# An eight-core spectral and attention kernel: PSUM splits 1024 columns wide, and another order of GpSimd's work

## The chip, the cores and the metric

The program runs on all 8 cores of one Trainium2 chip. Each core takes 8 of the 64 images, and nothing passes between cores. The metric is the device time in microseconds (us) of the slowest core. TensorE multiplies, ScalarE and VectorE read the products out of PSUM, GpSimd works on SBUF only, and the DMA queues bring weights in. Column by column the views call these engines PE, ACT, DVE, POOL and SP; PEld is TensorE's weight load.

## The reference, cut to what matters

```
h = lift(x, grid)                       # 1x1 convolution, 32 channels, 64x64 images
for i in range(4):                      # the layers
    x1 = irfft2(modes_i * rfft2(h))     # only 24 x 12 modes are kept
    x1 = relu(w1_i x1 + b1_i)           # 1x1 convolution over the channels
    h  = h + w2_i x1 + b2_i
h = q2(relu(q1 h + b))                  # the head: one value per pixel, so (64, 64, 64) tokens
h = h + retention(layernorm(h));  h = h + moe(layernorm(h))      # 8 experts, 2 chosen
h = h + relu_attention(layernorm(h)); h = h + moe2(layernorm(h))
```

## The kernel before

The Fourier transforms are matrix products with constant tables. A layer l (0 to 3) has two parts on each core. The first works on the few kept modes in fp32: `d_product`, `lift`, `transposes`, `mix`, `to_channels`, `w1_mix`. The second, called the pixel part here, goes through the images: `t_product` and `u_product` transform back, a ReLU follows, and `g_product` transforms the result forward along y for the next layer. The pixel part runs over eight units n = 0 to 7, each four output channels.

The pixel part multiplies in fp16, with each operand split into a high and a low half. For a unit n the split goes so. `u_product(l, n)` is 12 matmuls into two PSUM banks of 512 columns each, i = 0 and 1 in turn; even units use banks U0 and U1, odd units Q0 and Q1 (G0 and G1 in the last layer, `u_banks`). ScalarE then writes `r_h = relu(bank)` in fp16 (L891), and VectorE `r_l = max(bank, 0) - r_h` (L1023), one instruction for each bank. Beside them ScalarE and VectorE split the T product, which lies in a pair of banks held as one tensor, in one instruction of 1024 columns each (`t_h` L848, `t_l` L958). Four semaphores order it: `u_ps`, `r_high` and `r_low` count one for each bank, two for a unit; `t_high` and `t_low` one for each T product.

TensorE's order in a pixel part of layers 0 to 2 is u(0), t(1), u(1), g(0), u(2), t(2), g(1), u(3), g(2), u(4), t(3), g(3), u(5), g(4), u(6), g(5), u(7), g(6), g(7). `u_product(n)` waits at its start for `r_low` of unit n-2, since it writes the same banks, and before its last four matmuls for `t_low`. `g_product(n)` is 24 short matmuls, 12 on each half i: it waits for `r_high` of the half, and before its third matmul (the first that reads `r_l`) for `r_low` of the half. After g(7) come the first pieces of `q_product`, the head's sum over the layer before, which the next layer's first part uses to fill gaps (L662, 12 matmuls a unit), and then `d_product`. In layer 3 there is no `g_product`; `q_product(3, n-1)` stands where g(n-1) stood, and q(7) ends the part. Its matmuls wait for `r_high` of both halves, then for `r_low` of half 0 and of half 1.

GpSimd has one queue in program order. `g_split(l)` (L348) cuts the y spectra of units 0 to 5 into halves, from two SBUF buffers `g_full` that ScalarE fills (L901); ScalarE waits there for the split of two units earlier (`gp_low`). `q_split(l)` (L336) makes the head's table for layer l: three instructions over 2048 columns. `head_share(l)` (L355) adds two blocks of the head's sums, which ScalarE has copied out of the Q banks (`q_sum`, L883). Two counters join the queue to the rest: `q_rdy` before `q_product(l, 0)`, and `acc_rdy`, for which ScalarE and VectorE wait at the start of layers 2 and 3 and VectorE ahead of the head. After the layers GpSimd prepares the token stage's weights.

## Time and profile before

| | us |
|---|---|
| median of 3 runs | 284.94 (284.8 to 285.25) |
| the profiled execution | 287.88 |
| its span on the slowest core, core 6 | 285.9 |
| spans of the eight cores | 278.2 to 285.9 |
| TensorE, VectorE, ScalarE, GpSimd busy on core 6 | 271.3, 166.3, 127.2, 111.4 |

The span goes from the first to the last instruction of one core; the device time has 2.0 us more around it. All positions below are microseconds from the span's start on core 6. Matmuls are pipelined, so that their rows overlap and a block's length is read from one block's start to the next one's.

### The profile page before, as it was taken

To read this page: it belongs to the slowest core of one execution; us is meant where nothing else is said; L and a number is where in the kernel's file an instruction comes from.
4 is the path that set the end of the run, shared out by engine and by line. 5 is a ranking of instruction groups with operands and counts; after the bars stand their busy time and mean duration, and the time that the engine had idled before them with its cause. 6 is when DMAs were issued, how large, how long until landed. Compare 5 with 4: busy or idle time off the path is not lost.

```text
span 285.9 us, 7252 instructions; the slowest of 8 cores (278.2 to 285.9 us)
## 1 busy us (share of the span) xinstructions
PE 271.3 (95%) x3115; PEld 183.3 (64%) x3115; DVE 166.3 (58%) x371; ACT 127.2 (44%) x241; POOL 111.4 (39%) x95
## 2 busy tenths in 40 slices
PE   8999899999999999999999989999999988999892
PEld 4779855668876565779846648797544345466452
DVE  5072658755446567372556673537375476787784
ACT  2042657742346568241648661445254441370240
POOL 5000069699400699300009999930000012173113
PEclk9999999999999999999999999999999989799999
DMA  6999700000180000000710000000000000000000
GB/s 142 318 289 357 224 1 2 3 2 2 37 284 14 2 2 2 2 0 2 236 59 1 3 2 3 2 2 0 2 0 2 0 0 2 0 3 0 0 2 18
DMA packets 3365, 14.50 MB, mean 51 GB/s; under 512 B 905, under 2 KB 1094, under 8 KB 3206
## 3 DMA queue, kind: packets, MB, share of 16 engines
q1 hardware_dynamic: 3248, 13.94, 15.5%
q8 instruction: 25, 0.41, 0.6%
q10 hardware_dynamic: 86, 0.09, 0.1%
q14 instruction: 6, 0.05, 0.1%
HBM read 13.91 MB, written 0.13 MB: 49 GB/s over the span
## 4 chain that ended last, share of the span: by engine, by line
PE 76%; DVE 13%; POOL 4%; ACT 3%; issue 2%; DMA 1%; DVEq 0%; ACTq 0%; POOLq 0%
PE bank_q L637 14%; DVE y_split L1005 6%; PE bank_u L599 6%; PE bank_q L459 5%; PE bank_g L541 5%; PE bank_q L599 4%; PE bank_u L541 4%; PE bank_t L576 4%; PE bank_g L615 3%; PE bank_g L512 3%; PE bank_t L541 3%; PE bank_t L650 2%; PE bank_g L599 2%; DVE r_l L1023 2%; PE bank_u L512 2%
## 5 line engine op out<-in xcount | busy, mean ns | idle before, releaser
L341 POOL TENSOR_TENSOR q_full<-pack_rest,q_w_spread 128x2048 f32<-128x2048 f32 x4 | 14.8, 3710 | 87.3 <-PE bank_q L637 53.9
L1023 DVE SCALAR_TENSOR_TENSOR r_l<-bank_u,r_h 128x512 f16<-128x512 f32 x32 | 20.6, 686 | 22.7 <-ACT r_h L891 22.6
L409 POOL TENSOR_TENSOR s_block_diagonal<-s_block_diagonal,minus_half 128x2 f32<-128x2 f32 x8 | 5.6, 696 | 58.3 <-DVE s_block_diagonal L1071 58.3
L459 PE MATMUL bank_q<-zeros 128*128 128x512 f16 x75 | 25.3, 472 | 0.9 <-DVE zeros L950 0.9
L637 PE MATMUL bank_q<-r_h,q_h 64*128 64x512 f16 x128 | 25.8, 380 | 0.0
L637 PE MATMUL bank_q<-r_l,q_h 64*128 64x512 f16 x128 | 25.5, 376 | 0.0
L637 PE MATMUL bank_q<-r_h,q_l 64*128 64x512 f16 x128 | 25.5, 376 | 0.0
L891 ACT ACTIVATE r_h<-bank_u 128x512 f16<-128x512 f32 x32 | 17.4, 595 | 15.7 <-PE bank_u L599 15.7
L958 DVE TENSOR_TENSOR t_l<-bank_t,t_h 128x1024 f16<-128x1024 f32 x16 | 19.6, 1225 | 7.4 <-ACT t_h L848 5.7
L615 PEld LDWEIGHTS bank_g<-pack_half,r_h 128*128 128x128 f16 x384 | 16.1, 96 | 6.8 <-issue 3.8
L576 PEld LDWEIGHTS bank_t<-pack_half,y_split 112*128 112x128 f16 x256 | 14.4, 98 | 8.8 <-issue 6.4
L615 PE MATMUL bank_g<-pack_half,r_l 128*128 128x48 f16 x192 | 17.7, 183 | 1.8 <-DVE r_l L1023 1.3
L576 PE MATMUL bank_t<-pack_half,y_split 112*128 112x128 f16 x256 | 17.9, 220 | 1.4 <-DVE y_split L1005 1.4
L615 PE MATMUL bank_g<-pack_half,r_h 128*128 128x48 f16 x384 | 18.9, 183 | 0.2
L848 ACT ACTIVATE t_h<-bank_t 128x1024 f16<-128x1024 f32 x16 | 16.4, 1026 | 5.6 <-PE bank_t L576 5.6
L353 POOL TENSOR_TENSOR gs_l<-mode_products,gs_h 128x384 f16<-128x384 f32 x18 | 18.0, 1000 | 1.4
L1023 DVE SCALAR_TENSOR_TENSOR r_l<-bank_q,r_h 128x512 f16<-128x512 f32 x24 | 15.4, 683 | 4.2 <-ACT r_h L891 4.2
L615 PEld LDWEIGHTS bank_g<-pack_half,r_l 128*128 128x128 f16 x192 | 15.0, 96 | 2.6 <-DVE r_l L1023 2.5
L599 PE MATMUL bank_u<-t_h,pack_half 32*128 32x512 f16 x128 | 16.6, 377 | 0.0
L346 POOL TENSOR_TENSOR q_l<-q_full,q_h 128x2048 f16<-128x2048 f32 x4 | 16.3, 4080 | 0.3
L863 ACT ACTIVATE s_block_diagonal<-bank_t 32x384 f32<-32x384 f32 x16 | 7.7, 481 | 18.8 <-PE bank_t L523 18.6
L541 PE MATMUL bank_g<-mode_weights,s_block_diagonal 128*64 128x64 f32 x256 | 15.9, 279 | 0.0
(268 smaller groups left out, 621.8 us busy)
## 6 DMA issues: line engine op xcount, KB each, us to landing
mode_weights<-in_w_modes SPq DMA_DIRECT2D x12, 768.0 KB, 7.9
mode_weights<-in_split SPq DMA_DIRECT2D x1, 2024.0 KB, 11.2
pack_rest<-in_rest SPq DMA_DIRECT2D x1, 831.5 KB, 13.9
head_acc<-in_x_head SPq DMA_DIRECT2D x4, 128.0 KB, 12.3
pack_half<-in_half SPq DMA_DIRECT2D x1, 312.0 KB, 13.8
pack_token<-in_token SPq DMA_DIRECT2D x1, 298.0 KB, 17.4
pack_fwd<-in_fwd SPq DMA_DIRECT2D x1, 160.0 KB, 2.9
pack_first<-in_first SPq DMA_DIRECT2D x1, 134.0 KB, 3.1
```

What stands on the lines that cost most here:

```text
L353: P.tensor_tensor(y_spectrum(t, 1, n), t.g_full[n % 2], y_spectrum(t, 0, n), ALU.subtract).then_inc(gp_low, 1)
L459: mm(bank[:], t.zeros[:].broadcast_to((128, 128)), t.zeros[:].broadcast_to((128, COLS)), start=True, stop=True)
L541: last = mm(o[:, :, j], t.s_bd[:, g, j, :, 2 * x3 + p], t.modes[l % 2][:, g, j, 2 * x3 + p], start=True, stop=True)
L576: last = mm(T[:, 128 * b:128 * b + 128], t.ys[0:112, b, 8 * p:8 * p + 8].rearrange("p a n -> p (a n)"), c["inv_x_h" if i == 0 else "inv_x_ ...
L599: last = mm(u_banks(l, n)[i][:], c["inv_y_" + b][own, 128 * k:128 * k + 128], t.t1[a][own, n // 2 % 2, k], start=(step == 0), stop=(step = ...
L615: last = mm(o, t.r[a][:, n, i, 128 * q:128 * q + 128], c["fwd_y_" + b], start=(a == 0 and b == "h"), stop=(a == 1))
L637: last = mm(QB[h][:], t.q[b][half, l % 2, 2 * n + i].rearrange("p m y -> p (m y)"), t.r[a][half, n, i], start=(first and i == 0 and step = ...
L848: A(t.t1[0][:, n % 2].rearrange("p k (b x) -> p k b x", x=S), T[:].rearrange("p (b k x) -> p k b x", k=2, x=S), cp).then_inc(t_high, 1)
L891: A(t.r[0][:, n, h], u_banks(l, n)[h][:], ACT.Relu).then_inc(r_high, 1)
L958: V.tensor_tensor(t.t1[1][:, n % 2].rearrange("p k (b x) -> p k b x", x=S), T[:].rearrange("p (b k x) -> p k b x", k=2, x=S), t.t1[0][:, n ...
L1005: V.tensor_tensor(t.ys[LO:LO + ROW, b, :, 0:KY], W1_BANKS[b // 2][64 * (b % 2):64 * (b % 2) + ROW, 0:C * KY].rearrange("p (a n) -> p a n", ...
L1023: V.scalar_tensor_tensor(t.r[1][:, n, h], u_banks(l, n)[h][:], 0.0, t.r[0][:, n, h], ALU.max, ALU.subtract).then_inc(r_low, 1)
```

## The change

Four things change.

1. The six PSUM tensors u0, u1, g0, g1, q0, q1 become three of two banks each, U, G and Q. The old names are halves of them, so each product lies in a neighbouring pair of banks.
2. `r_h` and `r_l` of a unit are one instruction of 1024 columns each, in place of two of 512.
3. `u_ps`, `r_high` and `r_low` count one for each unit. TensorE therefore waits once, for the whole unit: `g_product` for all of `r_high` before its first matmul and for all of `r_low` before its third, and q(7) of layer 3 for all of `r_low` before its fifth.
4. GpSimd's order in layers 1 and 2 was `q_split(l + 1)`, `g_split(l)`, `head_share(l)`. It becomes `head_share(l)`, `g_split(l)`, `q_split(l + 1)`.

```diff
@@ -235,14 +235,14 @@
         t = allocate(nc, ctx, d)
         c = t.c
         T = ctx.enter_context(nc.psum_tensor("bank_t", [128, 2 * COLS], f32))
-        U0, U1, G0, G1, Q0, Q1 = (ctx.enter_context(nc.psum_tensor("bank_" + n, [128, COLS], f32)) for n in ("u0", "u1", "g0", "g1", "q0", "q1"))
-        T0, T1 = T[:, 0:COLS], T[:, COLS:2 * COLS]
-        LEFT, RIGHT = (T0, T1, U0[:]), (U1[:], G0[:], G1[:])
-        W1_BANKS = (T0, U1[:], T1, G0[:])
+        U, G, Q = (ctx.enter_context(nc.psum_tensor("bank_" + n, [128, 2 * COLS], f32)) for n in "ugq")
+        (T0, T1), (U0, U1), (G0, G1), (Q0, Q1) = ((x[:, 0:COLS], x[:, COLS:2 * COLS]) for x in (T, U, G, Q))
+        LEFT, RIGHT = (T0, T1, U0), (U1, G0, G1)
+        W1_BANKS = (T0, U1, T1, G0)
         MIX = (RIGHT, LEFT, RIGHT)
         TB, UB, GB, QB = (T0, T1), (U0, U1), (G0, G1), (Q0, Q1)
         FULL = ((0, 1, 4, 6, 7), (0, 1, 2, 3))
-        HID_BANKS, Y_BANKS = (T0, T1, U0[:]), (U1, G0, G1, Q1)
+        HID_BANKS, Y_BANKS = (T0, T1, U0), (U1, G0, G1, Q1)
         UNITS = L * OG
         SUMS = 5
 
@@ -285,8 +285,8 @@
         def u_banks(l, n):
 
             if n % 2 == 0:
-                return UB
-            return QB if l < L - 1 else GB
+                return U
+            return Q if l < L - 1 else G
 
         def experts_of(n):
 
@@ -372,12 +372,10 @@
                     pool.wait_ge(acc_img, h + 1)
                     P.tensor_tensor(v, v, t.g2[:, None, S * h:S * h + S].broadcast_to((128, B, S)), ALU.add).then_inc(acc_rdy, 1)
 
-                q_split(2)
-                g_split(1)
-                head_share(1)
-                q_split(3)
-                g_split(2)
-                head_share(2)
+                for l in range(1, L - 1):
+                    head_share(l)
+                    g_split(l)
+                    q_split(l + 1)
 
 
                 count = [0]
@@ -592,26 +590,25 @@
                         if step == 4:
                             pe.wait_ge(t_low, l * OG // 2 + n // 2 + 1)
                         for i in range(2):
-                            if step == 0 and n >= 2:
-
-                                pe.wait_ge(r_low, 2 * (l * OG + n - 2) + i + 1)
+                            if step == 0 and i == 0 and n >= 2:
+
+                                pe.wait_ge(r_low, l * OG + n - 1)
                             own = slice(32 * (2 * (n % 2) + i), 32 * (2 * (n % 2) + i) + 32)
-                            last = mm(u_banks(l, n)[i][:], c["inv_y_" + b][own, 128 * k:128 * k + 128], t.t1[a][own, n // 2 % 2, k], start=(step == 0), stop=(step == 5))
-                            if step == 5:
-                                last.then_inc(u_ps, 1)
+                            last = mm(u_banks(l, n)[:, COLS * i:COLS * i + COLS], c["inv_y_" + b][own, 128 * k:128 * k + 128], t.t1[a][own, n // 2 % 2, k], start=(step == 0), stop=(step == 5))
+                    last.then_inc(u_ps, 1)
 
                 def g_product(l, n):
 
                     if n >= 2:
 
                         pe.wait_ge(g_full, l * GP + n - 1)
+                    pe.wait_ge(r_high, l * OG + n + 1)
                     for i in range(2):
-                        pe.wait_ge(r_high, 2 * (l * OG + n) + i + 1)
                         for q in range(BQ):
                             o = GB[n % 2][:, 96 * q:96 * q + 96].rearrange("p (m o) -> p m o", o=O4)[:, :, O2 * i:O2 * i + O2]
                             for a, b in ((0, "h"), (0, "l"), (1, "h")):
-                                if a == 1 and q == 0:
-                                    pe.wait_ge(r_low, 2 * (l * OG + n) + i + 1)
+                                if a == 1 and q == 0 and i == 0:
+                                    pe.wait_ge(r_low, l * OG + n + 1)
                                 last = mm(o, t.r[a][:, n, i, 128 * q:128 * q + 128], c["fwd_y_" + b], start=(a == 0 and b == "h"), stop=(a == 1))
                     last.then_inc(g_ps, 1)
 
@@ -624,17 +621,17 @@
                     if l == 0 and n == 0:
                         pe.wait_ge(head_w, 2)
 
-                    pe.wait_ge(r_low, 2 * (l * OG + (n if l == L - 1 else OG - 1) + (0 if last_unit else 1)))
+                    pe.wait_ge(r_low, l * OG + (n if l == L - 1 else OG - 1) + (0 if last_unit else 1))
                     if last_unit:
 
-                        pe.wait_ge(r_high, 2 * UNITS)
+                        pe.wait_ge(r_high, UNITS)
                     for i in pairs:
                         for step, (a, b) in enumerate(((0, 0), (0, 1), (1, 0))):
                             if last_unit and a == 1:
-                                pe.wait_ge(r_low, 2 * (l * OG + n) + i + 1)
+                                pe.wait_ge(r_low, UNITS)
                             for h in range(2):
                                 half = slice(64 * h, 64 * h + 64)
-                                last = mm(QB[h][:], t.q[b][half, l % 2, 2 * n + i].rearrange("p m y -> p (m y)"), t.r[a][half, n, i],
+                                last = mm(QB[h], t.q[b][half, l % 2, 2 * n + i].rearrange("p m y -> p (m y)"), t.r[a][half, n, i],
                                           start=(first and i == 0 and step == 0), stop=(final and i == 1 and step == 2))
                     if 1 in pairs:
                         last.then_inc(q_ps, 1)
@@ -844,7 +841,7 @@
                     act.wait_ge(t_ps, n + 1)
                     if n >= 2:
 
-                        act.wait_ge(u_ps, 4 * (n - 2) + 4)
+                        act.wait_ge(u_ps, 2 * (n - 1))
                     A(t.t1[0][:, n % 2].rearrange("p k (b x) -> p k b x", x=S), T[:].rearrange("p (b k x) -> p k b x", k=2, x=S), cp).then_inc(t_high, 1)
 
                 for l in range(L):
@@ -880,15 +877,14 @@
 
                         act.wait_ge(q_ps, l * OG)
                         for h in range(2):
-                            A(t.q_sum[:, h], QB[h][:], cp).then_inc(q_out, 1)
+                            A(t.q_sum[:, h], QB[h], cp).then_inc(q_out, 1)
                     for n in range(OG + 1):
                         if n < OG:
-                            for h in range(2):
-                                act.wait_ge(u_ps, 2 * (l * OG + n) + h + 1)
-                                if l > 0 and h == 0:
-
-                                    act.wait_ge(q_ps, (l - 1) * OG + n + 1)
-                                A(t.r[0][:, n, h], u_banks(l, n)[h][:], ACT.Relu).then_inc(r_high, 1)
+                            act.wait_ge(u_ps, l * OG + n + 1)
+                            if l > 0:
+
+                                act.wait_ge(q_ps, (l - 1) * OG + n + 1)
+                            A(t.r[0][:, n].rearrange("p i n -> p (i n)"), u_banks(l, n)[:], ACT.Relu).then_inc(r_high, 1)
                         if n % 2 == 0 and n // 2 + 1 < OG // 2:
                             t_high_part(l, n // 2 + 1)
                         if n >= 1 and l < L - 1:
@@ -1018,9 +1014,9 @@
                         V.tensor_tensor(t.wvo_l[0:64], G0[0:64, 0:D], t.wvo_h[0:64], ALU.subtract).then_inc(wvo_sb, 1)
                     for n in range(OG + 1):
                         if n < OG:
-                            for h in range(2):
-                                dve.wait_ge(r_high, 2 * (l * OG + n) + h + 1)
-                                V.scalar_tensor_tensor(t.r[1][:, n, h], u_banks(l, n)[h][:], 0.0, t.r[0][:, n, h], ALU.max, ALU.subtract).then_inc(r_low, 1)
+                            dve.wait_ge(r_high, l * OG + n + 1)
+                            V.scalar_tensor_tensor(t.r[1][:, n].rearrange("p i n -> p (i n)"), u_banks(l, n)[:], 0.0, t.r[0][:, n].rearrange("p i n -> p (i n)"),
+                                                   ALU.max, ALU.subtract).then_inc(r_low, 1)
                         if n % 2 == 0 and n // 2 + 1 < OG // 2:
                             t_low_part(l, n // 2 + 1)
                         if n - 1 >= GP and l < L - 1:
```

GpSimd's queue at the start of layer 1, as a piece of the difference. `gs_h` and `gs_l` are `g_split`, `head_acc` with `d_spectrum` is `head_share`, and the three rows over 2048 columns are `q_split`:

```order
 L373 TENSOR_TENSOR head_acc<-head_acc,grid_part 128x512
-L341 TENSOR_TENSOR q_full<-pack_rest,q_w_spread 128x2048
-L344 CAST q_h<-q_full 128x2048
-L346 TENSOR_TENSOR q_l<-q_full,q_h 128x2048
+L359 TENSOR_TENSOR head_acc<-head_acc,d_spectrum 128x512 x2
 L351 CAST gs_h<-mode_products 128x96x4
 L353 TENSOR_TENSOR gs_l<-mode_products,gs_h 128x96x4
```

The table of `q_split(2)` no longer stands in front of the twelve instructions of `g_split(1)`; the two additions of `head_share(1)` do. The same queue at the end of layer 1 and the start of layer 2:

```order
 L353 TENSOR_TENSOR gs_l<-mode_products,gs_h 128x96x4
-L359 TENSOR_TENSOR head_acc<-head_acc,d_spectrum 128x512 x2
 L341 TENSOR_TENSOR q_full<-pack_rest,q_w_spread 128x2048
 L344 CAST q_h<-q_full 128x2048
 L346 TENSOR_TENSOR q_l<-q_full,q_h 128x2048
+L359 TENSOR_TENSOR head_acc<-head_acc,d_spectrum 128x512 x2
 L351 CAST gs_h<-mode_products 128x96x4
 L353 TENSOR_TENSOR gs_l<-mode_products,gs_h 128x96x4
```

`head_share(1)` has left its place behind `g_split(1)`. The three table rows are `q_split(3)` before and `q_split(2)` now, and `head_share(2)` has come in front of `g_split(2)`.

VectorE at the end of the pixel part of layer 0, units 5 to 7, before:

```order
L958 TENSOR_TENSOR t1_l<-bank_t,t1_h 128x1024 [waits t_high]
L1023 SCALAR_TENSOR_TENSOR r_l<-bank_q0,r_h 128x512 [waits r_high]
L1023 SCALAR_TENSOR_TENSOR r_l<-bank_q1,r_h 128x512 [waits r_high]
L1023 SCALAR_TENSOR_TENSOR r_l<-bank_u0,r_h 128x512 [waits r_high]
L1023 SCALAR_TENSOR_TENSOR r_l<-bank_u1,r_h 128x512 [waits r_high]
L1023 SCALAR_TENSOR_TENSOR r_l<-bank_q0,r_h 128x512 [waits r_high]
L1023 SCALAR_TENSOR_TENSOR r_l<-bank_q1,r_h 128x512 [waits r_high]
L1028 SCALAR_TENSOR_TENSOR gs_l<-bank_g0,gs_h 128x96x4 [waits g_high]
L1028 SCALAR_TENSOR_TENSOR gs_l<-bank_g1,gs_h 128x96x4 [waits g_high]
```

and with the change:

```order
L954 TENSOR_TENSOR t1_l<-bank_t,t1_h 128x1024 [waits t_high]
L1018 SCALAR_TENSOR_TENSOR r_l<-bank_q,r_h 128x1024 [waits r_high]
L1018 SCALAR_TENSOR_TENSOR r_l<-bank_u,r_h 128x1024 [waits r_high]
L1018 SCALAR_TENSOR_TENSOR r_l<-bank_q,r_h 128x1024 [waits r_high]
L1024 SCALAR_TENSOR_TENSOR gs_l<-bank_g,gs_h 128x96x4 [waits g_high] x2
```

A pair of instructions of 512 columns has become one of 1024, and nothing else has moved on this engine.

TensorE in g(7) of layer 0, before:

```order
L615 MATMUL bank_g<-pack_half,r_h 128x24x2 [waits r_high,g_copied]
L615 MATMUL bank_g<-pack_half,r_h 128x24x2
L615 MATMUL bank_g<-pack_half,r_l 128x24x2 [waits r_low]
L615 MATMUL bank_g<-pack_half,r_h 128x24x2 x2
L615 MATMUL bank_g<-pack_half,r_l 128x24x2
L615 MATMUL bank_g<-pack_half,r_h 128x24x2 x2
L615 MATMUL bank_g<-pack_half,r_l 128x24x2
L615 MATMUL bank_g<-pack_half,r_h 128x24x2 x2
L615 MATMUL bank_g<-pack_half,r_l 128x24x2
L615 MATMUL bank_g<-pack_half,r_h 128x24x2 [waits r_high]
L615 MATMUL bank_g<-pack_half,r_h 128x24x2
L615 MATMUL bank_g<-pack_half,r_l 128x24x2 [waits r_low]
```

and with the change:

```order
L612 MATMUL bank_g<-pack_half,r_h 128x24x2 [waits r_high,g_copied]
L612 MATMUL bank_g<-pack_half,r_h 128x24x2
L612 MATMUL bank_g<-pack_half,r_l 128x24x2 [waits r_low]
L612 MATMUL bank_g<-pack_half,r_h 128x24x2 x2
L612 MATMUL bank_g<-pack_half,r_l 128x24x2
L612 MATMUL bank_g<-pack_half,r_h 128x24x2 x2
L612 MATMUL bank_g<-pack_half,r_l 128x24x2
L612 MATMUL bank_g<-pack_half,r_h 128x24x2 x2
L612 MATMUL bank_g<-pack_half,r_l 128x24x2
L612 MATMUL bank_g<-pack_half,r_h 128x24x2 x2
L612 MATMUL bank_g<-pack_half,r_l 128x24x2
L612 MATMUL bank_g<-pack_half,r_h 128x24x2 x2
```

The ninth and tenth of these rows had waits of their own for the second half; now all waits stand at the first and the third matmul, and the rest of the product follows without one.

## Rows read from the trace of the kernel before

**Rows 1.** The waits: who waited for whom, us in total, times, longest.

```profile
PE bank_g L615 <- DVE r_l L1023: 1.3, 3, 0.4
ACT mode_products L901 <- POOL gs_l L353: 3.4, 2, 1.8
```

**Rows 2.** Busy time of stretches: bounds, length, engines (instructions), PEclk granted, DMA share, GB/s.

```profile
40.70:61.36 20.66, 20.04 (x338) 12.17 (x340) 15.08 (x22) 14.19 (x26) 17.28 (x16) 1.00 0.01 3
95.22:115.96 20.74, 20.12 (x338) 12.21 (x340) 14.26 (x20) 15.14 (x28) 19.89 (x17) 1.00 0.01 2
149.83:170.84 21.01, 20.26 (x338) 12.13 (x340) 14.25 (x20) 15.18 (x28) 20.10 (x17) 1.00 0.01 3
204.95:230.30 25.35, 25.34 (x241) 10.69 (x240) 13.89 (x19) 11.51 (x19) 0.00 (x0) 1.00 0.00 1
230.00:235.00 5.00, 3.95 (x25) 2.52 (x22) 3.71 (x17) 2.89 (x6) 0.78 (x2) 0.83 0.00 0
```

**Rows 3.** Groups of instructions by form: busy us, mean ns; idle before them.

```profile
L1023 DVE SCALAR_TENSOR_TENSOR r_l<-bank_u,r_h 128x512 f16<-128x512 f32 x32 | 20.6, 686 | 22.7 <-ACT r_h L891 22.6
L958 DVE TENSOR_TENSOR t_l<-bank_t,t_h 128x1024 f16<-128x1024 f32 x16 | 19.6, 1225 | 7.4 <-ACT t_h L848 5.7
L891 ACT ACTIVATE r_h<-bank_u 128x512 f16<-128x512 f32 x32 | 17.4, 595 | 15.7 <-PE bank_u L599 15.7
L848 ACT ACTIVATE t_h<-bank_t 128x1024 f16<-128x1024 f32 x16 | 16.4, 1026 | 5.6 <-PE bank_t L576 5.6
```

**Rows 4.** The chain that ended last, layer 1: start us, us, blocks of TensorE.

```profile
106.23 1.00 PE bank_t L576 x16
...
109.23 0.71 PE bank_g L615 x24
109.94 1.40 PE bank_u L599 x12
111.34 0.79 PE bank_g L615 x24
```

**Rows 5.** Timeline of TensorE, end of layer 1: start us, us, instruction [idle before].

```profile
111.27 0.22 PE L615 MATMUL bank_g<-pack_half,r_h 128*128 128x48 f16 x2
...
112.94 0.59 PE L599 MATMUL bank_q<-t_l,pack_half 32*128 32x512 f16 x4
...
114.94 0.20 PE L615 MATMUL bank_g<-pack_half,r_l 128*128 128x48 f16 x1 [0.43 <-DVE r_l L1023]
...
115.54 0.20 PE L615 MATMUL bank_g<-pack_half,r_l 128*128 128x48 f16 x1
...
115.89 0.39 PE L637 MATMUL bank_q<-r_h,q_h 64*128 64x512 f16 x2
```

**Rows 6.** Timeline of ScalarE in the pixel part of layer 1.

```profile
106.81 0.49 ACT L901 ACTIVATE mode_products<-bank_g 128x384 f32<-128x384 f32 x1 [1.57 <-POOL gs_l L353]
...
113.56 1.08 ACT L891 ACTIVATE r_h<-bank_q 128x512 f16<-128x512 f32 x2 [0.72 <-PE bank_q L599]
```

**Rows 7.** Timeline of VectorE, the last unit of layer 1.

```profile
114.19 1.29 DVE L1023 SCALAR_TENSOR_TENSOR r_l<-bank_q,r_h 128x512 f16<-128x512 f32 x2 [0.90 <-ACT r_h L891]
```

**Rows 8.** Timeline of GpSimd: layer 1, and its first token instruction.

```profile
95.37 3.71 POOL L341 TENSOR_TENSOR q_full<-pack_rest,q_w_spread 128x2048 f32<-128x2048 f32 x1 [20.91 <-PE bank_q L637]
...
105.13 0.51 POOL L351 CAST gs_h<-mode_products 128x384 f16<-128x384 f32 x1
...
114.45 2.50 POOL L359 TENSOR_TENSOR head_acc<-head_acc,d_spectrum 128x512 f32<-128x512 f32 x2
...
233.87 0.70 POOL L409 TENSOR_TENSOR s_block_diagonal<-s_block_diagonal,minus_half 128x2 f32<-128x2 f32 x1 [45.64 <-DVE s_block_diagonal L1071]
```

**Rows 9.** Timeline of TensorE, u(7) and q(7) of layer 3.

```profile
226.96 0.59 PE L599 MATMUL bank_g<-t_l,pack_half 32*128 32x512 f16 x4
...
229.25 0.39 PE L637 MATMUL bank_q<-r_l,q_h 64*128 64x512 f16 x2
```

More of the change, by code:

```diff
@@ L458, in keep_warm @@
                     for _ in range(count):
-                        mm(bank[:], t.zeros[:].broadcast_to((128, 128)), t.zeros[:].broadcast_to((128, COLS)), start=True, stop=True)
+                        mm(bank, t.zeros[:].broadcast_to((128, 128)), t.zeros[:].broadcast_to((128, COLS)), start=True, stop=True)
                 pe.wait_ge(warm, 1)
```

## The prediction

> **What bounds the kernel now.** I read the waits first, then the busy time of the four pixel parts, the timelines of their last units, and the groups by form for the prices. TensorE sets the pace of the pixel parts: it is busy 20.04 of 20.66 us in layer 0 and 25.34 of 25.35 us in layer 3, at a granted clock of 1.00, which is the 2.4 GHz level, while VectorE is busy 15.08 and 13.89 us and ScalarE less [rows 2]. In all of it TensorE waits 1.3 us for `r_l`, three times [rows 1]: once at the end of each of layers 0 to 2, where only g(7) is left. There VectorE's second half of `r_l` ends at 114.19 + 1.29 = 115.48 [rows 7], and its matmul starts at 115.54 [rows 5]. Everything after hangs on that point. The second limit is GpSimd in layers 1 and 2: the head's table takes 95.37 to 105.13 [rows 8], ScalarE waits 3.4 us in two waits for the split behind it [rows 1, 6], and these parts last 20.74 and 21.01 us against 20.66 in layer 0 [rows 2].
>
> So the change lengthens instructions that end a chain, on engines that are not full, and shortens a wait that only just reaches TensorE.
>
> **The wide splits, price of one.** No wide `r_h` or `r_l` is in this trace, but `t_h` and `t_l` have the same 1024 columns, read the same kind of bank pair and write the same type: 1026 and 1225 ns, against 595 and 686 ns for 512 columns [rows 3]. I take 1.03 and 1.225. The bounds are 0.60 and 0.69 us, if a second bank were free, and two narrow ones back to back, 1.08 and 1.29 [rows 6, 7]; I take the `t` rows, nearest in shape. ScalarE saves 0.05 and VectorE 0.065 us per unit, 1.6 and 2.1 us over 32 units, all in engines with idle time. What counts is the time from the last matmul of u(n) to the first matmul on `r_l`.
>
> Before, from rows of u(7), layer 1: the last matmul ends at 112.94 + 0.59 = 113.53 and ScalarE starts at 113.56, 0.03 later [rows 5, 6]. Its first half ends at 114.15, VectorE starts at 114.19, and the first `r_l` matmul runs at 114.94 [rows 5, 7]: 1.41 us for half 0, and 115.54 - 113.53 = 2.01 us for half 1. Now it is 0.03 + 1.03 + 0.03 + 1.225 + 0.06 = 2.37 us for the whole unit, since VectorE can start only when all of `r_h` is there. The overlap of the halves is lost.
>
> The Trainium skill (Perfetto Trace Analysis, Optimizing Scalar/DVE Operations) says of such a case that grouping raises throughput if the engine is saturated, and that breaking instructions up can finish work sooner where the engine is not saturated but holds up another. By its second half the change is a loss, as in the sum below; by its first half it would be a gain, a rival below.
>
> **Tail of layers 0 to 2.** g(7) runs two of its 24 matmuls, then waits until 113.53 + 2.37 = 115.90. The other 22 take what a product takes less its first two, 0.71 - 0.05 = 0.66 us [rows 4], so the next block starts at 116.55 in place of 115.89 [rows 5]: +0.66 us. Behind it twelve matmuls of `q_product` need nothing new, and ScalarE's and VectorE's last splits of g(7) shift with it, so nothing absorbs the delay.
>
> **Middle of layers 0 to 2.** From the last matmul of u(5) to the third of g(5) lie g(4) and u(6), 0.71 + 1.40 [rows 4]; measured, u(5) ends at 109.23 [rows 4] and g(5) starts at 111.27 [rows 5], so `r_l` is due 2.04 + 0.05 = 2.09 us after the end. It comes after 2.37: a new stall of 0.28 us. g(6) stands 0.28 later for the same reason and is due at 2.37: no second stall. For g(1) to g(4) a t product, 0.9 to 1.0 us [rows 4], lies in the way, and the slack is 0.6 us or more; for g(0), t(1) and u(1) give 1.0 + 1.40 - 0.01 = 2.39, a slack of 0.02. u(n+2) reuses the banks 3.7 us after u(n), and `t_l`, queued behind the later `r_l`, is due another 0.87 us on, so both keep about 1 us. That holds if ScalarE is not late, which is the next part.
>
> **GpSimd.** With the table behind `g_split`, the sums come first: two additions of 1.25 us [rows 8], from about 96.0 (the copies follow the same product that freed the table at 95.37 [rows 8]) to 98.5. The first `g_full` cannot be there before u(0), t(1), u(1) and g(0) are through, 95.22 + 1.40 + 1.00 + 1.40 + 0.71 = 99.7 [rows 2, 4], so GpSimd is free in time and ScalarE's wait ends. The gain is what layers 1 and 2 lie above layer 0, which has no such wait: 0.08 + 0.35 = 0.43 us [rows 2]; in layer 1 it is g(5), which lasts 0.79 in place of 0.71 us [rows 4]. Bounds: 0 and, if layer 0 hides a share of its own, twice that. The moved table (9.8 us) now ends near 124 in layer 1 and is wanted in layer 3; the one of layer 2 ends near 180 and is wanted by q(0) of layer 3, past 207. Beside the first part of a layer such a table does no harm: one runs there after layer 0, none after layer 1, and the first parts last 95.22 - 61.36 = 33.86 and 149.83 - 115.96 = 33.87 us [rows 2]. The later table pushes the preparation of the token weights by some 7 us, covered by the 45.6 us in which GpSimd idles before 233.87 [rows 8]. `acc_rdy` is reached earlier than before. The narrower semaphores, the joined tensors and the fewer waits cost nothing: u(n)'s two banks end within 0.1 us of each other, and the banks are the same in number.
>
> **Tail of layer 3.** u(7) ends at 226.96 + 0.59 = 227.55, the first `r_l` matmuls of q(7) ran at 229.25 [rows 9], unhindered. Now they start at 227.55 + 2.37 = 229.92: +0.67 us, and the head waits for them. q(0) has a slack of 0.02 us like g(0); the other q(n) have a further product between.
>
> **Sum.** 3 x (0.66 + 0.28) + 0.67 - 0.43 = 3.06 us. On the profiled execution that is 287.88 + 3.06 = 290.9 (span 285.9 to 289.0). That execution stands 2.94 us above the median of the runs; no term of the sum depends on what it spends there, so the same difference on the median gives 284.94 + 3.06 = 288.0 us.
>
> **Rivals.** A measurement of this kernel can tell about 0.2% from no change, 0.57 us.
> - *Forecast*, 288.0: chance 0.60.
> - *The tight places open too.* g(0), g(6) and q(0) have 0.02 us or none to spare. If the latency is 0.1 longer than my 2.37, each stalls 0.1 and each tail is 0.1 longer: 0.3 + 0.1 per layer 0 to 2, 0.2 in layer 3, +1.4 at most, taken at half: 288.7. Chance 0.12.
> - *The middle stall doesn't come*, because the latency is 0.1 to 0.3 shorter or the units drift apart: less 3 x 0.28, 287.2. Chance 0.13. For it: the margin is 0.28 in a latency of five terms. Against: each term is a row.
> - *GpSimd's order brings nothing* (the change does not do what it is for): layer 1 loses 0.08 only, and if ScalarE's wait was hidden all along the term is 0: 288.4. Chance 0.03.
> - *The clock.* g(7) leaves TensorE idle some 1.5 us instead of about 1. In 230 to 235, busy 3.95 of 5, the granted clock was 0.83, a part of it at 1.2 GHz; in layer 2, idle 0.75 of 21, it stayed 1.00 [rows 2]. If each tail cost 5 us at 0.83, 3 x 0.85 = 2.6 more: 290.6. Chance 0.05.
> - *Hidden delays*: what layers 0 to 2 lose is caught up in the first part that follows, and only layer 3's 0.67 and the gain are left: 285.2, within 0.2%. Against it: `d_product` follows `q_product` with no gap, and the fp32 part is a chain. Chance 0.04.
> - *Grouping pays*, the other side: if ScalarE and VectorE set the pace inside the parts, the 2.1 us that VectorE saves come off, and with GpSimd's gain it is 284.94 - 2.1 - 0.4 = 282.4. It decides where TensorE waits in the middle of a part; it waits only at the ends [rows 1], and VectorE is idle a quarter of the time [rows 2]. Chance 0.03.
>
> By the page named above a VectorE instruction on PSUM costs about 125 ns of access; an estimate by that figure would put the saving at 32 x 0.125 = 4.0 us, where the rows here give 2.1.
>
> **Numbers.** 288.0 is the likeliest. The first four cases lie within 287.2 to 288.7; with 0.4 us for measurement and the cores' spread the range is 286.8 to 289.1, which leaves out clock, hidden delays and grouping, 0.12. Faster by over 0.2%: 0.03. Within it: 0.04. Slower: 0.93.
>
> **What would show it.** A wide `r_h` near 1.03 and `r_l` near 1.22 us. The wait of g(7) for `r_l` as one of 1.2 to 1.6 us, three times, with the next block 0.66 later after u(7)'s end; a wait of 0.2 to 0.3 us at g(5) in layers 0 to 2; one of about 0.67 inside q(7) of layer 3. No wait of ScalarE for GpSimd in the pixel parts of layers 1 and 2, and the parts of layers 0, 1 and 2 of one length, near 21.6 us; layer 3 near 26.0. Wrong it would be if VectorE's wide instruction were under 0.9 us, if TensorE's stalls were caught up before the next pixel part, or if the clock fell behind the tails.

## The result and the profile after

| | before | after |
|---|---|---|
| median, us | 285.1 (4 runs, 284.8 to 287.95) | 293.3 (4 runs, 293.1 to 293.44) |
| the profiled execution | 287.88 | 293.1 |
| its span on the slowest core | 285.9 | 291.3 (core 4) |
| spans of the eight cores, mean | 278.2 to 285.9, 282.6 | 285.9 to 291.3, 287.9 |

The ratio is 1.0264, 95% interval 1.0199 to 1.033: slower, as forecast, but by 8.2 us against the shown median and not by 3.06. It lies outside the range of 286.8 to 289.1. Since the time is that of the slowest of eight cores, and the medians of the kernel before went from 285.1 to 287.15 between sets of runs, the mean span over all cores and runs stands beside the ratio below. In a second set (the run e5_changed_again) the medians stand 6.3 us apart (285.76 and 292.1), and the mean span rose by 7.1 us. Ratios and mean spans leave out the few runs in which one die was slower, at a lower clock.

The page of the changed kernel, its head and its clock in 40 slices:

```profile
span 291.3 us, 7188 instructions; the slowest of 8 cores (285.9 to 291.3 us)
PE 272.8 (94%) x3115; PEld 184.2 (63%) x3115; DVE 163.9 (56%) x339; ACT 126.6 (43%) x209; POOL 111.9 (38%) x95
PEclk9999999999999999799999999999999977999997
```

VectorE did save its 2.4 us (166.3 to 163.9), and it bought nothing. There is a new 7 in the 17th slice, which is the end of layer 1. In the token stage two 7 stand side by side; the page of the kernel before has 8, 9 and 7 there, so the clock falls in that stage without the change as well. The groups of instructions, with busy time, mean ns and idle time before them:

```profile
L1018 DVE SCALAR_TENSOR_TENSOR r_l<-bank_u,r_h 128x1024 f16<-128x1024 f32 x16 | 19.6, 1225 | 25.0 <-ACT r_h L887 25.0
L887 ACT ACTIVATE r_h<-bank_u 128x1024 f16<-128x1024 f32 x16 | 16.4, 1025 | 18.5 <-PE bank_u L597 18.5
```

These are the prices taken from the `t` rows, 1.03 and 1.225 us [rows 3]. The stretches of the four pixel parts on core 4, in the columns of [rows 2]:

```profile
40.41:62.04 21.63, 20.04 (x339) 12.16 (x340) 14.39 (x14) 13.95 (x18) 18.22 (x16) 1.00 0.01 3
95.96:117.77 21.81, 20.22 (x338) 12.31 (x340) 13.65 (x12) 15.03 (x20) 14.03 (x15) 0.99 0.01 2
153.03:174.66 21.63, 20.04 (x339) 12.16 (x340) 13.65 (x12) 15.03 (x20) 13.84 (x15) 1.00 0.01 2
```

Against 20.66, 20.74 and 21.01 they are 0.97, 0.89 and 0.62 us longer, not counting the 0.18 that the clock takes inside the second. TensorE is busy 20.04 us in the first as before: all that was added is waiting. The chain that ended last, end of layer 1 on core 4 (start us, us, what):

```profile
107.97 0.60 PE bank_g L612 x24
108.57 1.42 PE bank_q L597 x12
...
110.02 1.03 ACT r_h L887
...
111.07 1.24 DVE r_l L1018
...
112.36 0.72 PE bank_g L612 x22
113.08 1.42 PE bank_q L597 x12
...
114.52 1.03 ACT r_h L887
...
115.58 1.24 DVE r_l L1018
...
116.86 0.91 PE bank_g L612 x22
117.77 0.54 PE bank_q L634
```

Two stalls per layer now end the chain, where one did. The first is the middle stall: u(5) ends at 109.99 and g(5) goes on at 112.36, 2.37 us later. (The chain names both odd units by `bank_q`.) The second is the tail, 2.36 us from 114.50 to 116.86. So far this is the forecast. What comes behind the tail is not. TensorE at that point, first by the timeline (start us, us, instruction, idle before it), then by short stretches, whose figure before the last two is the granted clock:

```profile
115.69 0.21 PE L612 MATMUL bank_g<-pack_half,r_h 128*128 128x48 f16 x2 [0.50 <-ACT r_h L887]
116.86 0.20 PE L612 MATMUL bank_g<-pack_half,r_l 128*128 128x48 f16 x1 [0.96 <-DVE r_l L1018]
...
117.70 0.61 PE L634 MATMUL bank_q<-r_h,q_h 64*128 64x512 f16 x2
118.10 0.64 PE L634 MATMUL bank_q<-r_h,q_l 64*128 64x512 f16 x2
```
```profile
113.00:115.00 2.00, 2.00 (x39) 1.09 (x36) 1.22 (x1) 1.09 (x3) 1.32 (x3) 1.00 0.03 8
115.00:117.00 2.00, 0.54 (x16) 0.35 (x11) 1.42 (x2) 0.93 (x2) 2.00 (x2) 1.00 0.00 0
117.00:119.00 2.00, 2.00 (x30) 1.12 (x29) 0.82 (x2) 0.49 (x1) 1.94 (x2) 0.54 0.00 0
117.20:120.50 3.30, 3.30 (x30) 1.31 (x26) 0.62 (x2) 0.49 (x1) 3.23 (x2) 0.50 0.00 0
119.00:121.00 2.00, 2.00 (x21) 0.89 (x18) 0.00 (x0) 0.00 (x0) 1.92 (x2) 0.61 0.00 0
121.00:123.00 2.00, 2.00 (x51) 2.00 (x49) 0.23 (x1) 0.49 (x1) 2.00 (x1) 1.00 0.04 8
```

TensorE is busy 0.54 of 2 us, and then the granted clock drops, just as work is there again: from 117.2 to 120.5 it is 0.50, the 1.2 GHz level. A pair of matmuls of `q_product` takes 0.61 to 0.64 us in place of 0.39 [rows 5], and the block of twelve 2.67 in place of 1.40. Now TensorE waits twice in g(7), 0.50 + 0.96 = 1.46 us. Before, its longest wait there was 0.43 us [rows 5], and with two short ones beside it TensorE was idle 0.62 us of the same tail, on core 6 of the kernel before:

```profile
113.50:115.90 2.40, 1.78 (x52) 1.45 (x50) 1.71 (x3) 1.47 (x3) 2.40 (x3) 1.00 0.00 0
```

**How often.** A fall shows as a block of `q_product` behind g(7) of 2.0 to 2.7 us in place of 1.40. In the profiled execution of the changed kernel, 10 of the 24 tails (three on each of eight cores) have one, at least one on every core; in that of the kernel before, none. Each costs about 1.6 us until the next pixel part: from the start of layer 1's part to that of layer 2's, 57.03 to 57.09 us on the four cores that lost the clock there, and 55.47 on the four that didn't.

**The last layer.** The end of layer 3 and the head, same chain:

```profile
231.54 1.03 ACT r_h L887
...
232.59 1.24 DVE r_l L1018
...
233.88 1.06 PE bank_q L634 x8
...
235.97 3.01 PE bank_u L717 x16
```

Layer 3 takes 26.19 us in place of 25.35: 0.70 at the tail (231.51 to 233.88 is 2.37 again) and 0.14 at q(0). The first token product then takes 3.01 us. It was 1.94 on each core of the kernel before whose chain runs through it; after, it is 2.02 to 3.01 on all eight, mean 2.40.

**The sum, by the cores' means.** From the first pixel product of layer 0 to that of layer 3 the cores took 164.27 us before and 168.68 after, +4.41: 0.97 + 0.89 + 0.62 = 2.48 of stalls, and 1.93 behind the tails that lost their clock (10 falls on 8 cores at 1.6 us make 2.0). From layer 3's start to the end they took 80.23 and 82.15, +1.92: 0.84 of stalls, 1.08 in the token stage. Stalls, less GpSimd's gain, are 3.32 us in all; what is left is the clock, 3.0 us here. The spans differ by 5.3 and not by 6.3, because in this execution the pixel part of layer 0 happened to start 1.1 us earlier after than before.

### The profile page after: what moved, and what is told of

Its sections match the earlier page's. It is cut to its first block, busy times and chain, and to the rows that moved or that the text cites. A ratio compares the mean times of both kernels' runs of the same rounds, so it can differ in the third digit from the quotient of the medians.

```text
span 291.3 us, 7188 instructions; the slowest of 8 cores (285.9 to 291.3 us)
## 1 busy us (share of the span) xinstructions
PE 272.8 (94%) x3115; PEld 184.2 (63%) x3115; DVE 163.9 (56%) x339; ACT 126.6 (43%) x209; POOL 111.9 (38%) x95
## 4 chain that ended last, share of the span: by engine, by line
PE 79%; DVE 14%; ACT 4%; issue 1%; POOL 1%; DVEq 0%
PE bank_q L634 14%; PE bank_u L597 6%; DVE y_split L1001 6%; PE bank_q L597 6%; PE bank_q L457 5%; PE bank_g L539 5%; PE bank_t L574 5%; PE bank_g L612 4%; PE bank_u L539 4%; PE bank_g L510 3%; DVE r_l L1018 3%; PE bank_t L539 3%; ACT r_h L887 2%; PE bank_t L647 2%; PE bank_g L597 2%; PE bank_u L510 2%
## 5 line engine op out<-in xcount | busy, mean ns | idle before, releaser
L1018 DVE SCALAR_TENSOR_TENSOR r_l<-bank_u,r_h 128x1024 f16<-128x1024 f32 x16 | 19.6, 1225 | 25.0 <-ACT r_h L887 25.0
L634 PE MATMUL bank_q<-r_l,q_h 64*128 64x512 f16 x128 | 26.1, 384 | 0.5 <-DVE r_l L1018 0.5
L457 PE MATMUL bank_q<-zeros 128*128 128x512 f16 x75 | 24.4, 457 | 0.9 <-DVE zeros L946 0.9
L359 POOL TENSOR_TENSOR head_acc<-head_acc,d_spectrum 128x512 f32<-128x512 f32 x4 | 5.0, 1264 | 51.2 <-ACT d_spectrum L880 51.2
L887 ACT ACTIVATE r_h<-bank_u 128x1024 f16<-128x1024 f32 x16 | 16.4, 1025 | 18.5 <-PE bank_u L597 18.5
L1018 DVE SCALAR_TENSOR_TENSOR r_l<-bank_q,r_h 128x1024 f16<-128x1024 f32 x12 | 14.7, 1225 | 7.5 <-ACT r_h L887 7.4
```

What stands on the lines that cost most here:

```text
L457: mm(bank, t.zeros[:].broadcast_to((128, 128)), t.zeros[:].broadcast_to((128, COLS)), start=True, stop=True)
L634: last = mm(QB[h], t.q[b][half, l % 2, 2 * n + i].rearrange("p m y -> p (m y)"), t.r[a][half, n, i], start=(first and i == 0 and step == 0 ...
L887: A(t.r[0][:, n].rearrange("p i n -> p (i n)"), u_banks(l, n)[:], ACT.Relu).then_inc(r_high, 1)
L1018: V.scalar_tensor_tensor(t.r[1][:, n].rearrange("p i n -> p (i n)"), u_banks(l, n)[:], 0.0, t.r[0][:, n].rearrange("p i n -> p (i n)"), AL ...
```

## The experiments

**GpSimd's order and the wide splits apart.** The changed kernel with the old order (e1_wide_only), and the kernel before with the new order (e2_order_only; again as e9_order_again in another set). The edit, in e1 from + to -, in e2 and e9 from - to +:

```diff
-                q_split(2)
-                g_split(1)
-                head_share(1)
-                q_split(3)
-                g_split(2)
-                head_share(2)
+                for l in range(1, L - 1):
+                    head_share(l)
+                    g_split(l)
+                    q_split(l + 1)
```

> The wide splits and the joined PSUM tensors of the change, with GpSimd's old order (q_split, g_split, head_share in layers 1 and 2). Theory A (stalls plus clock): the stalls of the tails and of g(5) are here as in the changed kernel, the longer wait of g(7) lets the granted clock fall behind a tail on each core, and GpSimd's 0.4 us, or more because ScalarE is now later, is lost on top: 1.0 to 2 us above the changed kernel's 293.3, so 294.3 to 295.5. Theory B (GpSimd's order is what costs the unexplained 5 us, through the head sums or the moved table beside the first parts): near 288.4, the stalls alone.

> The kernel before with GpSimd's new order alone (head_share, g_split, q_split in layers 1 and 2), narrow splits. Theory A: ScalarE's wait for the split goes, 0.4 us faster than before, 284.5 to 284.8, and the granted clock at the ends of layers 0 to 2 stays 1.00. Theory B: slower by up to 5 us, near 290, with the clock falling in the layers.

> GpSimd's new order alone with narrow splits, once more, since its interval (0.9945 to 1.0001 of before) just reaches 1. The pixel parts of layers 0 to 2 last 20.66 us each, which is 0.43 us less in all than before. Theory A: 0.997 to 0.999 of before, an interval that leaves 1 out or just touches it. If the gain was chance, 1.000.

Measured: the wide splits alone 291.76 us, ratio 1.0211 (1.0164 to 1.0259), mean span +6.5 us. The order alone 286.52 us, ratio 0.9973 (0.9945 to 1.0001), mean span -0.8; again 286.26 us, 0.997 (0.9932 to 1.0008), mean span -0.5. In e1 the falls are there, behind 9 of 24 tails, and a row of the waits that e2 has no longer:

```profile
ACT mode_products L899 <- POOL gs_l L353: 3.2, 2, 1.6
```

In e2 the part of each of layers 0 to 2 lasts 20.66 us; the first and last blocks of layer 0's, on core 1 (the part ends where the x12 block of `q_product` starts):

```profile
38.35 1.40 PE bank_u L597 x12
...
59.01 1.40 PE bank_q L635 x12
```

So the order is worth the forecast 0.43 us in the trace (0.08 in layer 1, 0.35 in layer 2), just under what the times can show, and the loss comes with what e1 has and e2 has not, the wide splits with their coarser waits and the joined tensors. On the median of 285.1 us e1's ratio is 291.1 us: neither theory's figure. Theory A's falls are there, but e1 is not slower than the changed kernel, as theory A had it. With wide splits the order is worth 0.36 us in the trace: the parts of layers 1 and 2 last 21.80 us each in e1 and 21.62 in the changed kernel where the clock holds. In the layers' stretch it is 168.9 us in e1, with 9 falls, against 168.7 with 10 (means of the cores).

**The wide splits with TensorE kept busy.** The changed kernel with six matmuls on zeros ahead of g(7), in the gap of layers 0 to 2. They write a bank that is free there, and take nothing away.

```diff
                     if l < L - 1:
+                        keep_warm(6, T0)
                         g_product(l, OG - 1)
```

> The changed kernel with six matmuls on zeros (128x512, into the T bank, which is free there) ahead of g(7) in layers 0 to 2, 1.3 us of work inside a wait of about 1.7 us. Theory A: the granted clock stays 1.00 behind the tails, the stalls stay as long as they are; the 1.4 to 1.6 us per fall comes back: 293.3 less 1.5 to 3, so 290.3 to 291.8, and less if the token stage's clock also changes. Rival C (the clock has no part; the median's 5 us beyond the forecast come from something else in the layers): no change, 293.3, or slower by what the six matmuls add.

Measured: 290.41 us, ratio 1.013 (1.0089 to 1.0171), mean span +3.4 us where the changed kernel has +7.1 (ratio 1.0241, below) and e1, in the same set, +6.5. The tail of layer 1 on core 4, timeline and stretches:

```profile
112.89 1.47 PE L457 MATMUL bank_t<-zeros 128*128 128x512 f16 x6
114.19 0.21 PE L612 MATMUL bank_g<-pack_half,r_h 128*128 128x48 f16 x2
114.72 0.20 PE L612 MATMUL bank_g<-pack_half,r_l 128*128 128x48 f16 x1 [0.31 <-DVE r_l L1019]
...
115.37 0.39 PE L634 MATMUL bank_q<-r_h,q_h 64*128 64x512 f16 x2
```
```profile
113.00:115.00 2.00, 1.69 (x21) 0.88 (x18) 1.57 (x2) 0.78 (x2) 2.00 (x2) 1.00 0.00 0
115.00:117.00 2.00, 2.00 (x36) 1.06 (x33) 0.68 (x2) 0.49 (x1) 1.94 (x2) 1.00 0.00 0
```

`r_l` comes as late as without the filler, the parts are 21.62 us each, and none of the 24 tails loses its clock. The layers' stretch is 166.82 us, 2.55 above the kernel before, which is the stalls alone. Useless work made the kernel some 3 us faster; rival C is out. This is the run that shows the cause in the layers, since against the changed kernel only the matmuls in the idle time differ. The token stage gained 1.1 us with it, for which no reason is shown (see the end of the next section).

**The last unit alone.** Which of the wide units does it? In e4 only unit 7 of each layer goes back to halves; in e6 only unit 7 is wide. e5 is the changed kernel once more, for the same set as e6. The edit is a list of the units split by halves, and counts that follow it (shortened). It also lets ScalarE ask for `q_ps` before `u_ps`, and in layers 1 and 2 ScalarE then starts its splits some 0.05 us later; this holds for e8 and e10 too.

```diff
+        NARROW = (7,)               # e4;  tuple(range(7)) in e6
+        ups = lambda u, i=1: sum(2 if v % OG in NARROW else 1 for v in range(u)) + (i + 1 if u % OG in NARROW else 1)
...
-                            act.wait_ge(u_ps, l * OG + n + 1)
+                            for h in range(2 if n in NARROW else 1):
+                                act.wait_ge(u_ps, ups(l * OG + n, h))
```

> The changed kernel, but unit 7 of every layer is split as before, in two instructions of 512 columns with a semaphore count for each half; units 0 to 6 stay wide. Theory A: the tails of layers 0 to 2 return to their old length (less 0.66 us each), q(7) of layer 3 too (less 0.7), and with the shorter idle of TensorE the clock no longer falls there; left are g(5)'s 0.28 us three times, q(0)'s 0.1, less GpSimd's 0.4: 284.9 + 0.5 to 0.9 = 285.4 to 285.8. Rival C: only 2.7 us less than 293.3, so near 290.6.

> The reverse of the run with a narrow last unit: GpSimd's new order, units 0 to 6 split by halves as before, and only unit 7 of each layer in one instruction of 1024 columns. Theory A: no stall at g(5), but the whole tails, 3 x 0.66 + 0.70 = 2.7 us, less GpSimd's 0.4 to 0.8, and the clock falls behind a tail as in the changed kernel, 2.5 to 3 us more on the mean span: mean span 4 to 5 us above before. Rival D (what makes the clock fall is the whole pixel part being thinner, its stalls and wide instructions together, not the one idle stretch of the tail): the clock keeps at 1.00 there, and it is 2 us above before.

> The changed kernel as it is, to have it on one chip with the others and with many runs of the kernel before beside it. With the kernel before at a median near 287 on this chip, 2.0 to 2.4% above it, 292.5 to 293.5; the mean span of all cores 6 us above that of before, 3.1 to 3.3 of it stalls and 2.5 to 3 the clock behind the tails.

Measured: e4 287.58 us, ratio 1.0026 (0.9997 to 1.0054), mean span +1.1; e6 290.87 us, 1.0197 (1.0162 to 1.0232), +5.4; e5 292.1 us, 1.0241 (1.0215 to 1.0267), +7.1. The tail of layer 1 in e4 on core 0, then that of layer 0 in e6 on core 4, by the chain:

```profile
109.69 0.72 PE bank_g L616 x22
110.42 1.44 PE bank_q L599 x12
...
111.91 0.61 ACT r_h L893
...
112.54 1.30 DVE r_l L1028 x2
...
113.88 0.42 PE bank_g L616 x10
114.31 1.40 PE bank_q L638 x12
```
```profile
54.09 1.03 ACT r_h L895
55.15 1.24 DVE r_l L1030
56.43 1.02 PE bank_g L616 x22
57.46 2.64 PE bank_q L638 x12
```

With unit 7 in halves the tail is as in the kernel before, no tail loses its clock, and the middle stall is what is left: layer 0's part is 20.95 us, 0.29 above 20.66. The parts of layers 1 and 2 last 21.13; of the 0.18 us more, about 0.11 is that later start of ScalarE at units 5 and 7, and 0.05 lies at g(0). On the median of 285.1 the ratio is 285.8 us, as theory A had it. With unit 7 alone wide there is no middle stall and the falls are all there, 10 of 24, as in e5. The last unit alone makes the falls of the layers; the other seven aren't needed. Rival D is out, and the mean span rose by more than the 4 to 5 us forecast. e5's median lies a little under its expectation, with a kernel before at 285.76 and not near 287, and its ratio a little over.

**Halves, but one wait for both.** e8 keeps the narrow instructions and only lets TensorE wait for the whole unit, as the change does. The lines taken out are those of e4.

```diff
+        NARROW = (0, 1, 2, 3, 4, 5, 6, 7)
-                            pe.wait_ge(r_high, ups(l * OG + n, i))
+                            pe.wait_ge(r_high, ups(l * OG + n, 1))
-                                    pe.wait_ge(r_low, ups(l * OG + n, i))
+                                    pe.wait_ge(r_low, ups(l * OG + n, 1))
-                                pe.wait_ge(r_low, ups(UNITS - 1, i))
+                                pe.wait_ge(r_low, ups(UNITS - 1, 1))
```

> GpSimd's new order, joined PSUM tensors, every unit split by halves in instructions of 512 columns, but TensorE waits as in the changed kernel: for both halves of r_high ahead of g(n), for both of r_low before its third matmul, and in q(7) of layer 3 for both of r_low. Only the waits are coarse. Theory A: each tail is 2.01 - 1.74 = 0.3 us longer than before and q(7) 0.3 us; no stall at g(5), since 2.01 is under the 2.09 that are there; in all 3 x 0.3 + 0.3 - 0.4 to 0.8 = 0.4 to 0.8 us above before if the clock stays, and up to 2.8 us more on the mean span if a tail that is 0.3 us longer is enough to let it fall.

Measured: 288.99 us, ratio 1.0115 (1.007 to 1.0161), mean span +2.4 us. Layer 1's tail on core 4:

```profile
109.84 0.21 PE L616 MATMUL bank_g<-pack_half,r_h 128*128 128x48 f16 x2 [0.62 <-ACT r_h L893]
110.58 0.20 PE L616 MATMUL bank_g<-pack_half,r_l 128*128 128x48 f16 x1 [0.54 <-DVE r_l L1028]
...
111.24 0.61 PE L638 MATMUL bank_q<-r_h,q_h 64*128 64x512 f16 x2
```

The waits sum to 1.16 us, between the 0.62 before and the 1.46 of the changed kernel, and so is the number of falls, 4 of 24. Coarser waits alone cost 0.3 us per part (20.96 us in layer 0) and a part of the clock; the lost overlap of the halves is the rest.

**What TensorE gains from filler in the kernel before.** e7 is e2 with four zero matmuls ahead of each g(7) and four behind q(7) of layer 3:

```diff
                     if l < L - 1:
+                        keep_warm(4, T0)
                         g_product(l, OG - 1)
                 q_product(L - 1, OG - 1)
+                keep_warm(4, T0)
```

> Narrow splits and GpSimd's new order, as in the run of that order alone, with four matmuls on zeros ahead of g(7) in layers 0 to 2 and four more between q(7) of layer 3 and the head, in waits of TensorE that are about 1 us long each. Theory A: the clock does not fall behind the narrow tails, so the fills there bring nothing; those ahead of the head may delay the fall of the clock in the token stage (230 to 242). Between no change against GpSimd's order alone (0.997 of before) and 1.5 us less. If the fills are longer than the waits, up to 0.5 us more.

Measured: 285.9 us, ratio 0.9976 (0.9943 to 1.0009), mean span -0.6 us: no more than the order alone. Where the clock holds, filler brings nothing.

**A version that keeps what is good.** e10 is the changed kernel with units 0, 5 and 7 in halves (`NARROW = (0, 5, 7)`), those that have no slack, and the other five wide.

> The changed kernel with units 0, 5 and 7 of each layer split by halves and the other five wide. Theory A: the three places where TensorE waits for a wide split are gone, the parts last 20.66 us, the clock stays, and the time is that of GpSimd's order alone, 0.997 to 0.999 of before: wide instructions that nobody waits for neither cost nor gain. Rival E (wide splits save engine time that shows once the stalls are gone): below GpSimd's order alone by up to 1 us. If g(6) stalls now, up to 0.3 us three times more.

Measured: 284.73 us, ratio 0.9937 (0.9905 to 0.997), mean span -0.7 us. Layer 0's part on core 1 is 61.22 - 40.56 = 20.66 us, as in e2:

```profile
40.56 1.40 PE bank_u L599 x12
...
61.22 1.40 PE bank_q L638 x12
```

The parts of layers 1 and 2 are 20.72 us, with the later start of ScalarE named above. It is the only version whose interval leaves 1 out below, and its ratio is lower than theory A's 0.997. But its mean span is that of the order alone (281.33 and 281.51 us in one set) and its parts are no shorter, so a gain of the wide splits (rival E) is not shown; the intervals of e9 and e10 overlap. It has the joined PSUM tensors too, so these cost nothing that shows.

## Why the prediction was wrong

The sign held, and the stalls came at their forecast size, 3.3 us of the 8.2; the clock step failed. By the prediction's own steps:

- **Prices.** 1.025 and 1.225 us, as taken. VectorE's saving was 2.4 us for the 2.1 forecast, and it is no term of the sum. The latency of a wide unit was forecast at 2.37 and is 2.37, 2.36 and 2.37 at g(5), g(7) and q(7).
- **Tails of layers 0 to 2.** +0.66 each was forecast; e6, where they are alone, has a part of 21.33 in layer 0, +0.67.
- **Middle stall at g(5).** 0.28 forecast, 0.29 in e4. g(6) has no second one. The rival without this stall is out.
- **Parts.** 21.6 forecast, 21.62 to 21.63 measured where the clock holds.
- **GpSimd.** -0.43 forecast and seen in the trace of e2, with ScalarE's wait gone. The later table and token weights did no harm. The rival that the order brings nothing is out.
- **Layer 3.** The tail 0.70 for 0.67. q(0), to which I had given a slack of 0.02 us, stalls for 0.14. That is the rival of the tight places, at one place and a tenth of a microsecond.
- **Hidden delays, grouping pays.** Neither: nothing is caught up behind the pixel parts, and VectorE's 2.4 us stay idle time. The Trainium skill (Perfetto Trace Analysis, Optimizing Scalar/DVE Operations) says that breaking instructions up may finish work sooner where an engine that isn't full causes bubbles in another. The trace agrees: VectorE is busy 56% of the span, and unit 7 in halves takes the mean span from +7.1 (e5) to +1.1 us (e4).
- **The step that failed: the clock.** The terms sum to 3.06 and the stalls to 3.32 us. The other half, 3.0 us, is what the rival named "The clock" said, to which I gave a chance of 0.05 and no place in the range. I reasoned from layer 2, where TensorE is idle 0.75 of 21 us at a clock of 1.00 [rows 2], to a gap of 1.5 us in one piece. That compares idle time over a whole part with idle time in one place: 0.62 of the 0.75 us lay in the tail, and the tail's is what went to 1.46. The row that bore on it was the other one, 3.95 of 5 us busy at 0.83 [rows 2], and it said that the clock does fall in this kernel when TensorE pauses. I also took the idle time of the tail before as about 1 us, where it was 0.62, and so the growth as too small. The rival's own price was made up wrongly too. It took 0.85 for every tail, 2.6 us; a fall costs about 1.6, but 10 of 24 tails fall, which makes 1.9 us per core, and the token stage loses another 1.1 us, which no rival had. With 3.0 us of clock on 3.3 of stalls the profiled executions are accounted for, 6.3 us in the mean of the cores. The second set, +7.1 in the mean, leaves 3.8 for the clock and whatever else varies. The rest of the 8.2 us between the first medians is not accounted for; they are four runs each, and the slowest core of each run.

The Trainium skill (TensorE: Matmul & The Clock Gate, A second HAM failure mode: psum-queue depth-cycling) tells of another kernel in which short idle times of TensorE between groups of matmuls made the clock go back and forth, and throughput was lost although a matmul at full clock was as fast as ever. The trace agrees: a pair takes 0.39 us at a granted clock of 1.00, before the change and in e3, and 0.61 to 0.64 behind a tail that has lost it.

**Open.** The token stage. The clock falls there in the kernel before as well (0.83 from 230 to 235 [rows 2]), and why more is lost with the change was not isolated. From layer 3's start to the end, less what layer 3 itself became longer, the cores' mean lies above that of the kernel before by 1.1 us in the changed kernel, 0.6 in e4, 0.5 in e6 and nothing in e3, each from one trace; between the traces of e2, e7, e9 and e10 this stage varies by 0.4. The changed kernel and e3 have the same stall in layer 3 and no filler there, and e4 has its last unit in halves there, so the wide tail of layer 3 alone does not decide it. Earlier falls alone don't either: every core of e6 lost the clock behind a tail of the layers, and on six of the eight the first token product ran at full speed, as it did on seven in e3, on six in e4, on three in e8, on one each in e1 and e5, and on none in the changed kernel's first trace.

## What to carry to other kernels

A longer instruction is cheaper per column and later with its first result: where a chain of engines ends on it, use it only for units that have slack, and keep the last one of each loop in halves. When a change lengthens the waits of TensorE at one place, price the clock behind that place as well, by the idle time that comes together there and not by the idle time summed over a part of 20 us. Whether one long wait does more than two neighbouring ones of the same sum, no run here separates. Two short runs can settle such a case before anything is rebuilt: zero matmuls in the gap, and the old form at the one unit that ends the chain.

## What was unexpected of the hardware

The clock answers to gaps much shorter than I thought, and not each time: with TensorE idle for 0.62 us in a tail (the kernel before) it fell behind 0 of 24 tails, with 1.1 to 1.2 us (e8) behind 4, with 1.5 us behind 10, in both traces of the changed kernel and in e6, and with 1.3 to 1.5 us (e1) behind 9. The same kernel on the same core falls in one layer and not in the next. And the price comes late: on core 4 the waiting itself is over at 116.86, at a granted clock of 1.00, and the 1.2 GHz level holds from about 117.2 to 120.5, where TensorE has all its work.
